# Two input loads in place of four, and pair 0 stored in three pieces

### What does this kernel compute?

```python
# A, B: (512, 32, 64) f32, W: (32, 64, 64) f32
proj = einsum('bfe,fde->bfd', A, W)
p = proj[:, :, None, :] * B[:, None, :, :]      # (512, 32, 32, 64)
return p.reshape(512, 32 * 32, 64)
```

### Which lines change?

The first load now holds A and W of pair 0 and all of B (576 KB), the second A and W of pairs 1 to 15 (960 KB). Pair 0 is multiplied and stored in three pieces: h=0 with the first 8 features of B, h=0 with the other 8, and h=1 with all 16 (256, 256 and 512 KB); PE reports h=0 and h=1 separately. Pairs 1 to 7 go by quadrants and start when the second load is in, in groups of one and six pairs. Pairs 8 to 15 use the doubled A, and GpSimd doubles 8 pairs instead of 12.

```diff
-PIECES = [(0, 0, HEAD_G), (0, HEAD_G, G)] + [(j, 0, G) for j in range(1, PAIRS)]
-GROUPS = (range(0, 1), range(1, 4), range(4, 8), range(8, 16))
+PIECES = ([(0, 0, 1, 0, 8), (0, 0, 1, 8, G), (0, 1, 2, 0, G)]
+          + [(j, 0, 2, 0, G) for j in range(1, PAIRS)])
+GROUPS = (range(0, 1), range(1, 2), range(2, 8), range(8, 16))
+DOUBLED = GROUPS[3]
...
-            sp.dma_start(head_sb[:, 0:in_head], head[:, :]).then_inc(head_loaded, 16)
-            sp.dma_start(head_sb[:, in_head:], b_rest[:, :]).then_inc(b_rest_loaded, 16)
-            sp.dma_start(aw_sb[:, 0:NEAR, :], aw_near[:, :, :]).then_inc(aw_near_loaded, 16)
-            sp.dma_start(aw_sb[:, NEAR:, :], aw_far[:, :, :]).then_inc(aw_far_loaded, 16)
+            sp.dma_start(head_sb[:, :], head[:, :]).then_inc(head_loaded, 16)
+            sp.dma_start(rest_sb[:, :, :], rest[:, :, :]).then_inc(rest_loaded, 16)
...
+            pool.wait_ge(rest_loaded, 16)
+            once = rest_sb[:, DOUBLED.start - 1:, 0:ROWS].rearrange("p j (o r) -> p j o r", o=1)
...
+            pe.wait_ge(head_loaded, 16)
+            quadrants(0, 0, head_sb[:, 0:AW], 0).then_inc(proj_ready, 1)
+            quadrants(0, 0, head_sb[:, 0:AW], 1).then_inc(proj_ready, 1)
+            pe.wait_ge(rest_loaded, 16)
+            for q in (1, 2):
+                for k, j in enumerate(GROUPS[q]):
                     for h in range(2):
+                        last = quadrants(q, k, rest_sb[:, j - 1, :], h)
                 last.then_inc(proj_ready, 1)
+            pe.wait_ge(a_doubled, 1)
+            for k, j in enumerate(DOUBLED):
...
+            dve.wait_ge(head_loaded, 16)
+            dve.wait_ge(proj_ready, 1)
+            multiply(0, 0, 0)
+            multiply(1, 0, 0)
+            dve.wait_ge(proj_ready, 2)
+            multiply(2, 0, 0)
+            for q in (1, 2, 3):
+                dve.wait_ge(proj_ready, q + 2)
+                for k, j in enumerate(GROUPS[q]):
+                    multiply(j + 2, q, k)
```

More of the change, by code:

```diff
@@ L11, with projected_pairwise_products @@
 E = 64
-PSUM_BANK = 512
 G = 16
-HEAD_G = 4
 PAIRS = 16
 ROWS = 64
-PIECES = [(0, 0, HEAD_G), (0, HEAD_G, G)] + [(j, 0, G) for j in range(1, PAIRS)]
-GROUPS = (range(0, 1), range(1, 4), range(4, 8), range(8, 16))
+AW = ROWS + E
+PSUM_BANK = 512
+PIECES = ([(0, 0, 1, 0, 8), (0, 0, 1, 8, G), (0, 1, 2, 0, G)]
+          + [(j, 0, 2, 0, G) for j in range(1, PAIRS)])
+GROUPS = (range(0, 1), range(1, 2), range(2, 8), range(8, 16))
+DOUBLED = GROUPS[3]
 def piece_spans():
     spans, at = [], 0
-    for _, g0, g1 in PIECES:
-        spans.append((at, at + 2 * (g1 - g0) * E))
+    for _, h0, h1, g0, g1 in PIECES:
+        spans.append((at, at + (h1 - h0) * (g1 - g0) * E))
         at = spans[-1][1]
     return spans
-def projected_pairwise_products(nc, head, b_rest, aw_near, aw_far, out):
+def projected_pairwise_products(nc, head, rest, out):
     SPANS = piece_spans()
-    NEAR = aw_near.shape[1]
-    AW = ROWS + E
-    FAR = 1 + NEAR
     with ExitStack() as ctx:
@@ L59, in projected_pairwise_products @@
         head_loaded = sem("head_loaded")
-        b_rest_loaded = sem("b_rest_loaded")
-        aw_near_loaded = sem("aw_near_loaded")
-        aw_far_loaded = sem("aw_far_loaded")
+        rest_loaded = sem("rest_loaded")
         a_doubled = sem("a_doubled")
@@ L71, in _ @@
         def _(sp):
-            in_head = AW + HEAD_G * E
-            sp.dma_start(head_sb[:, 0:in_head], head[:, :]).then_inc(head_loaded, 16)
-            sp.dma_start(head_sb[:, in_head:], b_rest[:, :]).then_inc(b_rest_loaded, 16)
-            sp.dma_start(aw_sb[:, 0:NEAR, :], aw_near[:, :, :]).then_inc(aw_near_loaded, 16)
-            sp.dma_start(aw_sb[:, NEAR:, :], aw_far[:, :, :]).then_inc(aw_far_loaded, 16)
+            sp.dma_start(head_sb[:, :], head[:, :]).then_inc(head_loaded, 16)
+            sp.dma_start(rest_sb[:, :, :], rest[:, :, :]).then_inc(rest_loaded, 16)
             sp.wait_ge(stored, 16 * len(PIECES))
@@ L94, in _ @@
         @block.tensor
         def _(pe):
[L96 to L103, removed]
-                    for h in range(2):
[L105 to L118, removed]
-                last.then_inc(proj_ready, 1)
@@ new lines, in quadrants @@
+            def quadrants(q, k, aw, h):
+                rows = slice(h * E, (h + 1) * E)
+                for half in range(2):
+                    last = nc.tensor.matmul(
+                        ps_proj[half * ROWS:(half + 1) * ROWS, q, h, k * E:(k + 1) * E],
+                        aw[rows, 0:ROWS], aw[rows, ROWS:AW], start=True, stop=True)
+                return last
+            pe.wait_ge(head_loaded, 16)
+            quadrants(0, 0, head_sb[:, 0:AW], 0).then_inc(proj_ready, 1)
+            quadrants(0, 0, head_sb[:, 0:AW], 1).then_inc(proj_ready, 1)
@@ new lines, in _ @@
+            pe.wait_ge(rest_loaded, 16)
+            for q in (1, 2):
+                for k, j in enumerate(GROUPS[q]):
+                    for h in range(2):
+                        last = quadrants(q, k, rest_sb[:, j - 1, :], h)
+                last.then_inc(proj_ready, 1)
+            pe.wait_ge(a_doubled, 1)
+            for k, j in enumerate(DOUBLED):
+                for h in range(2):
+                    rows = slice(h * E, (h + 1) * E)
+                    last = nc.tensor.matmul(
+                        ps_proj[:, 3, h, k * E:(k + 1) * E],
+                        a_twice[rows, k, :, :].rearrange("p o r -> p (o r)"),
+                        rest_sb[rows, j - 1, ROWS:AW], start=True, stop=True)
@@ L123, in multiply @@
             def multiply(n, q, k):
-                _, g0, g1 = PIECES[n]
+                _, h0, h1, g0, g1 = PIECES[n]
                 a, z = SPANS[n]
-                shape = [P, 2, g1 - g0, E]
-                proj = ps_proj[:, q, :, k * E:(k + 1) * E].rearrange("p h (o e) -> p h o e", o=1)
+                shape = [P, h1 - h0, g1 - g0, E]
+                proj = ps_proj[:, q, h0:h1, k * E:(k + 1) * E].rearrange("p h (o e) -> p h o e", o=1)
                 b = head_sb[:, AW + g0 * E:AW + g1 * E].rearrange("p (o g e) -> p o g e", o=1, e=E)
                 nc.vector.tensor_tensor(
-                    products[:, a:z].rearrange("p (h g e) -> p h g e", h=2, e=E),
+                    products[:, a:z].rearrange("p (h g e) -> p h g e", h=h1 - h0, e=E),
                     proj.to_broadcast(shape), b.to_broadcast(shape),
                     ALU.mult).then_inc(products_ready, 1)
[L134 to L144, removed]
+            dve.wait_ge(head_loaded, 16)
[8 more added lines that the diff above has]
+                    multiply(j + 2, q, k)
 def kernel(r_inputs_A, r_inputs_B, L0_rec_W):
@@ L153 @@
     batch, F, _ = A.shape
-    near = len(GROUPS[1])
     spans = piece_spans()
     nc = bacc.Bacc("TRN2", target_bir_lowering=False, num_devices=CORES)
-    head = nc.dram_tensor("head", (P, ROWS + E + HEAD_G * E), F32, kind="ExternalInput").ap()
-    b_rest = nc.dram_tensor("b_rest", (P, (G - HEAD_G) * E), F32, kind="ExternalInput").ap()
-    aw_near = nc.dram_tensor("aw_near", (P, near, ROWS + E), F32, kind="ExternalInput").ap()
-    aw_far = nc.dram_tensor("aw_far", (P, PAIRS - 1 - near, ROWS + E), F32, kind="ExternalInput").ap()
+    head = nc.dram_tensor("head", (P, AW + G * E), F32, kind="ExternalInput").ap()
+    rest = nc.dram_tensor("rest", (P, PAIRS - 1, AW), F32, kind="ExternalInput").ap()
     out = nc.dram_tensor("products", (P * spans[-1][1],), F32, kind="ExternalOutput").ap()
-    projected_pairwise_products(nc, head, b_rest, aw_near, aw_far, out)
+    projected_pairwise_products(nc, head, rest, out)
     W_cols = W.reshape(PAIRS, 2, E, E).transpose(1, 3, 0, 2).reshape(P, PAIRS, E)
```

23 lines of the change are left out of this document (9 added, 14 removed).

### Where does the old version spend its time?

One profiled execution on the slowest core, in us unless ns is written; L12 is line 12 of the kernel. 1 busy time (PEld: TensorE's weight loads), 2 busy tenths in 40 slices (PEclk: granted clock), 3 DMA queues, 4 the chain that ended last, 5 costly groups with the idle time before them and its releaser, 6 DMA issues.

```text
span 57.2 us, 228 instructions; the slowest of 8 cores (56.5 to 57.2 us)
## 1 busy us (share of the span) xinstructions
PE 6.8 (12%) x80; PEld 6.2 (11%) x80; DVE 35.4 (62%) x17; POOL 1.7 (3%) x5
## 2 busy tenths in 40 slices
PE   0030410099960000000000000000000000000000
PEld 0020400099950000000000000000000000000000
DVE  0009679999999999999999999999300000000000
POOL 1000001800000000000000000000000000000000
DMA  0696799999999999999999999999999999999940
GB/s 0 164 291 113 235 312 428 448 402 384 367 355 344 355 367 349 349 355 361 355 332 361 361 361 349 355 338 349 349 344 361 344 361 361 338 344 361 361 155 11
DMA packets 3024, 18.35 MB, mean 321 GB/s; under 512 B 336, under 2 KB 592, under 8 KB 1104
## 3 DMA queue, kind: packets, MB, share of 16 engines
q10 hardware_dynamic: 2448, 16.78, 82.5%
q1 hardware_dynamic: 576, 1.57, 10.5%
HBM read 1.57 MB, written 16.78 MB: 321 GB/s over the span
## 4 chain that ended last, share of the span: by engine, by line
DVE 54%; DMA 8%; DVEq 4%; PE 2%; SPq 1%; issue 0%
DVE products_sb L129 54%; DMA aw_sb<-aw_near 8%; DVEq L43 4%; PE ps_proj L116 2%; SPq L74 1%; SPq L73 1%
## 5 line engine op out<-in xcount | busy, mean ns | idle before, releaser
L129 DVE TENSOR_TENSOR products_sb<-ps_proj,head_sb 128x2048 f32<-128x2048 f32 (+2 forms) x17 | 35.4, 2155 | 5.1 <-PE ps_proj L116 5.1
L112 PE MATMUL ps_proj<-aw_sb,a_twice 64*128 64x64 f32 x48 | 5.4, 420 | 3.9 <-POOL a_twice L90 3.9
L112 PEld LDWEIGHTS ps_proj<-aw_sb,a_twice 64*128 64x128 f32 x48 | 5.2, 328 | 4.1 <-POOL a_twice L90 4.1
L90 POOL COPY a_twice<-aw_sb 128x1536 f32<-128x1536 f32 x1 | 1.5, 1462 | 9.4 <-DMA aw_sb<-aw_far 9.4
L116 PE MATMUL ps_proj<-aw_sb 64*64 64x64 f32 x24 | 0.9, 320 | 2.2 <-DMA aw_sb<-aw_near 2.2
L116 PEld LDWEIGHTS ps_proj<-aw_sb 64*64 64x64 f32 x24 | 0.7, 216 | 2.4 <-DMA aw_sb<-aw_near 2.4
L116 PE MATMUL ps_proj<-head_sb 64*64 64x64 f32 x8 | 0.5, 339 | 3.8 <-DMA head_sb<-head 3.8
L116 PEld LDWEIGHTS ps_proj<-head_sb 64*64 64x64 f32 x8 | 0.3, 203 | 3.8 <-DMA head_sb<-head 3.8
L157 POOL MEMSET const-float32-0.0<- 128x1 f32 x1 | 0.1, 98 | 0.2 <-issue 0.2
L157 POOL MEMSET const-bfloat16-1.0<- 128x1 bf16 x1 | 0.1, 101 | 0.0
L157 POOL MEMSET const-uint8-127<- 128x1 uint8 x1 | 0.1, 101 | 0.0
## 6 DMA issues: line engine op xcount, KB each, us to landing
products<-products_sb ACTq DMA_DIRECT2D x15, 1024.0 KB, 11.2
aw_sb<-aw_far SPq DMA_DIRECT2D x1, 768.0 KB, 7.7
products<-products_sb ACTq DMA_DIRECT2D x1, 768.0 KB, 5.9
head_sb<-b_rest SPq DMA_DIRECT2D x1, 384.0 KB, 3.7
products<-products_sb ACTq DMA_DIRECT2D x1, 256.0 KB, 5.6
head_sb<-head SPq DMA_DIRECT2D x1, 192.0 KB, 3.0
aw_sb<-aw_near SPq DMA_DIRECT2D x1, 192.0 KB, 4.8
```

What stands on the lines that cost most here:

```text
L90: nc.gpsimd.tensor_copy(a_twice[:, :, :, :], once.to_broadcast([P, PAIRS - FAR, 2, ROWS])).then_inc(a_doubled, 1)
L112: last = nc.tensor.matmul(ps_proj[:, q, h, k * E:(k + 1) * E], both, w, start=True, stop=True)
L129: nc.vector.tensor_tensor(products[:, a:z].rearrange("p (h g e) -> p h g e", h=2, e=E), proj.to_broadcast(shape), b.to_broadcast(shape), A ...
```

### How long did it take before?

| | us |
|---|---|
| median of 3 runs | 59.38 (59.26 to 59.56) |
| profiled execution's own time | 59.03 |
| its span (slowest core, core 3) | 57.2 |
| spans of all cores | 56.5 to 57.2 |
| DVE busy | 35.4 (62%) |
| PE busy | 6.8 (12%) |
| store queue (16.78 MB) | 82.5% of 16 DMA engines |
| load queue (1.57 MB) | 10.5% of 16 DMA engines |

### What did the forecast say?

Stores were taken as the bound: 44.6 us for the 15 after pair 0, ended by when the first can start without a hole. Pair 1's delay gave 59.38 + 0.45 = 59.8 us, range 59.1 to 60.5.

### What happened to the run time?

The edit cost 3.7% of the run time.

| | before | after |
|---|---|---|
| median of 4 runs, us | 59.47 (59.26 to 59.83) | 61.71 (61.56 to 61.95) |
| ratio to before, 95% interval | | 1.0368 (1.0322 to 1.0414) |
| profiled execution's own time, us | 59.03 | 61.71 |
| its span (slowest core), us | 57.2 (core 3) | 59.8 (core 2) |
| spans of all cores, us | 56.5 to 57.2 | 58.4 to 59.8 |

A forecast was written before the change was run, and what follows sets the result against it.

The forecast's parts named there:

- the first mechanism: Start of the store stream: pair 1 comes after pair 0's stores have drained, opening a hole that goes straight into the end.
- the delay of pair 1: DVE's work on pair 1, waiting for all 960 KB: ends near 10.3 us, 0.4 to 0.7 us later than now.
- Stores bound the kernel at 353 GB/s: Steady state: the 15 stores after pair 0 take 15.7 MB / 353 GB/s = 44.6 us whatever the compute engines do.
- When the second load lands: The 960 KB load before pair 1: lands at 4.7 + 2.8 = 7.5 us at 353 GB/s, at worst near 9.
- its own worst case: Load of 960 KB before pair 1: landing at worst near 9 us, where 7.5 was expected.
- this dip: Loads at the start: the fall to 55 GB/s at 4.5 to 5.0 us, with four loads queued, may go.
- The first load lands at 4.7: Head with all of B, 576 KB: in at 4.7 us; PE takes about 0.3, so DVE starts at 5.0 instead of 4.33.
- The GpSimd copy and the matmuls by quadrants: Compute beside the store stream: both lie under DVE's lead and cost nothing.

### Why was the prediction wrong?

The prediction said slower, by a later start of pair 1's store, and gave 59.8 us with a range to 60.5; measured were 61.71 us, 2.24 us over the kernel before and not 0.45. The direction and the first mechanism hold. One term of the sum, the delay of pair 1, was put at about a third of its size or less, and a second mechanism, which the prediction put at nothing, is there.

**The main cause** is a pair of things, and the runs do not rank them. Pair 1 waits for one load of 960 KB, which lets the stream of stores run dry for 1.9 us; and PE's longer program brings a block of instructions through a DMA engine, which then ends last and alone. Each alone, put into the kernel before, costs nearly what the whole change costs: with only the loads of A and W merged it took 60.97 us (ratio 1.0345), with only pairs 4 to 7 by quadrants 60.95 us (1.0347). With both taken out of the kernel after, 59.39 us (1.0066) are left of 61.71 (1.0368); the 0.7% that stay were not told apart (the larger first load, pair 0 in three pieces, and the finer groups of that run). The prices do not add up: 3.45 and 3.47 points alone, 3.68 together, though the merged load in the kernel before opened a wider hole than the change does (3.0 us). Taken out of the kernel after, the instruction block gives back 1.1 points and the wait 0.5, which is not clear of the noise; put back onto the kernel without both, they cost 2.5 and 1.9. In the records of the profiled executions it looks the other way round: the bulk of the stores ends 1.6 us later, and the last packets lag 0.7 us more behind it (means of eight cores). So no single split of the 3.7% is shown.

**Stores bound the kernel at 353 GB/s, and a delay of pair 1's store goes straight into the end:** right. The rate was 351 GB/s after, the first packet of pair 1's store moved by 1.8 us, and the end of the bulk by 1.6.

**When the second load lands: this term of the sum failed.** It was put at 7.5 us, from the first load at 4.7 and 353 GB/s behind it, "at worst near 9", and DVE was to start pair 1 at 7.9 to 8.3. On the profiled core it landed at 9.13, and pair 1 started at 9.73; the mean of the cores went from 7.9 to 9.8. So pair 1 was delayed by 1.9 us and not by 0.4 to 0.7. The prediction did not carry its own worst case into the sum: with 0.4 us for PE, a landing near 9 gives a start near 9.4, 1.9 us later than the 7.48 of the kernel before, and 59.38 + 1.9 = 61.3 us, beyond the range. Two things made the load late. The first is a dip. The loads did move 366 to 421 GB/s between 3.5 and 5.0 us, but then 138 GB/s from 5.5 to 6.0 and 31 GB/s from 6.0 to 6.5. In the kernel before, the windows already showed 55 GB/s from 4.5 to 5.0 us with four loads queued, and the prediction let this dip go with the number of loads; with two it came as well, later. The second follows from it: pair 0's stores, which the prediction gave no bytes beside the load, start at 7.5 us on the profiled core and share the engines with the rest of it. From 5.0 to 9.2 us the queue of the loads moved 0.50 MB and that of the stores 0.41 MB, for which 353 GB/s would need 1.2 us (an estimate). What each of the two cost was not measured. In the kernel before the same stretch cost less, since pairs 1 to 3 needed 192 KB only, and DVE had their products under way while the other 768 KB came in. With that small load back and the instruction block gone, pair 1 started at 8.5 in the mean.

**The first load lands at 4.7, PE takes 0.3 us, and DVE starts at 5.0:** the landing was about right on the profiled core (PE started at 4.80), but the other cores differ: DVE started pair 0 between 5.2 and 7.0 us on the eight cores, before between 3.8 and 4.7. The 0.3 us did not come: DVE started 0.60 us behind PE, before 0.57, although PE now reports h=0 by itself. In the whole change both are hidden behind the second load, for which DVE waited at least 0.5 us on every core; with the second load split the late first load shows, and sets the slowest core.

**"The GpSimd copy and the matmuls by quadrants lie under DVE's lead and cost nothing": wrong.** The copy and PE do lie under DVE's lead. But 8 more matmuls in the program, which are 16 matmuls and 16 weight loads more on the page, bring one packet of instructions of 16.4 KB through one DMA engine, 0.96 us in the profiled case. One engine then ends last, with the other fifteen idle: a DMA share of 0.06 for the last 2 us. That it is the instructions and not the quadrants is shown by the kernel before with the two matmuls of its last pair issued nine times over: nothing else changed, PE was 23% busy, and it took 60.72 us, ratio 1.0284 (1.0225 to 1.0343), with the same packet and the same tail. Page "Runtime: NRT & Kernel Launch" of the Trainium skill, section "Instruction fetch mechanics", says that an engine's instructions are refilled in blocks of 16 KiB over a DMA queue of the sequencer's own while the current block runs, and that the cost of passing such a border is "mostly hidden". The size and the own queue agree with this trace (16.4 KB, one packet on q8), and so does that PE did not stop: it is busy for all of the time from 12 to 14 us, in which the packet runs. The cost is not hidden here, where the DMA engines are the bound: put into the kernel before, the packet came with 1.76 us (the two matmuls repeated) and 2.06 us (four pairs by quadrants), and the measurement decides.

**How far the link from the packet to the tail is shown.** The trace does not say which engine a packet ran on. But the tail goes with the packet in all eight kernels: with it (the kernel after; the kernel after with its second load split; the kernel before with four pairs by quadrants; the kernel before with two matmuls repeated) the mean lag is 1.3 to 1.8 us, without it (the kernel before, the same with the loads merged, and the two kernels with 12 pairs on doubled A) 0.3 to 0.7. It also begins with the packet. Each store has sixteen small packets of 4 bytes when it is nearly through. With the two matmuls repeated, the last of the sixteen comes at most 0.4 us after the fifteenth in the first four stores, and 1.0 to 2.2 us after it in the fifth, in which the instruction packet runs, on all eight cores, and it stays late to the end. In the four kernels without the packet it is never more than 0.6 us late. Why one engine loses more than the 0.9 to 1.7 us of the packet itself is not shown.

### What carries over to other kernels?

Where stores are the bound, follow the first full store, not the engines' busy shares: the bytes that the first compute step waits for should be few, and here a smaller number of loads was worth nothing, as it made that step wait for bytes that it doesn't use. Estimate a load's landing from landings in the same stretch of the trace, with its dips and with the stores that start beside it, carry the worst landing that you name into the range, and look at all the cores, since the slowest one counts. Look for an instruction row in the DMA queues after any change that lengthens an engine's program: in this kernel, whose stores keep all 16 DMA engines full nearly to the end, one fetch puts one of them behind, and the end waits for it, although the engine whose program grew has time to spare.

### What did the runs show of the hardware that was not expected?

- One instruction packet of 16.4 KB took 0.9 to 1.7 us of one DMA engine in the four kernels that had it, and came with 1.76 us more time (two matmuls repeated, 60.72 against 58.96 us) and 2.06 us (four pairs by quadrants, 60.95 against 58.89), more than the packet itself. One engine falls 1.0 to 2.2 us behind in the store in which the packet comes. Why it loses more than the packet's own time stays open.
- The lagging engine does not catch up over some 37 us of stores (from 18.6 us to 56, matmuls repeated), and works alone at the end at 25 GB/s. The 16 engines together moved 351 GB/s in the bulk, which is 22 for each. That leaves a lagging engine little room to catch up, which is an estimate from these two rates.
- The loads at the start run into a dip, with four of them and with two: 55 GB/s from 4.5 to 5.0 us with four, 31 GB/s from 6.0 to 6.5 with two, on the slowest cores. The cause was not looked for.
- A first load of 576 KB landed at times that differ by core: pair 0's first product started between 5.1 and 7.7 us in the four kernels that have it, and with 192 KB between 3.7 and 4.7 in the other four.
